# Graph attention over a dense adjacency matrix: the packed adjacency bits run four halves ahead of the masks instead of three

## The edit

`LEAD` goes from 3 to 4. ScalarE signs both pieces of a fifth half (the first of supertile 2) ahead of its loop, and copies the pack and the bits of the fourth half there. TensorE's first granule packs the fourth half, as before, and turns it at its end; its second granule begins with the pack of the fifth half. From there each granule packs the half four further on, and each `step` of ScalarE signs the half five further on. The buffers, the ring and the order of the masks stay.

```diff
-    LEAD = 3
+    LEAD = 4
...
                 copy_bits(2, 1, 0)
                 sign(0, 1, 3)
+                sign(0, 2, 0)
+                copy_pack(3, 1)
+                sign(0, 2, 1)
+                copy_bits(3, 1, 1)
                 for b in range(NB):
                     for i in range(GR):
                         step(b, b % 2, i, first=(b == 0), last=(b == NB - 1))
...
                     pq = (i + LEAD) % 2
                     if c == 0 and not first:
                         pe.wait_ge(acc_copied, b * 6 + 3 * h - 3)
+                    if first and i == 1:
+                        for part in range(2):
+                            pack(packing - 1, 1 - pq, part)
                     sums(b, c, h, 1)
 
                     if within(packing - 1) and not (first and i == 0):
...
                     if i == 0 and not first:
                         end_round(b - 1, 1)
+                    if first and i == 0:
+
+                        packing, pq = packing - 1, 1 - pq
                     if within(packing):
                         for part in range(2):
                             pack(packing, pq, part)
                     weigh_rows(b, c, h).then_inc(granule_done, 1)
+                    if first and i == 0:
+                        turn(packing, pq)
```

## What the kernel has to compute

```python
h  = relu(layernorm(x))                       # (8192, 64)
Wh = h @ W
e  = (Wh @ a_src)[:, None] + (Wh @ a_dst)[None, :]
e  = where(e > 0, e, 0.2 * e)
scores = where(adj > 0, e, -9e15)
out = x + elu(softmax(scores, axis=1) @ Wh)
```

## Baseline

| | before |
|---|---|
| median of 3 runs | 770.02 us (769.82 to 770.67) |
| the profiled execution | 768.41 us, span 766.7 us |
| TensorE matmuls busy | 707.1 us, 92% |
| VectorE busy | 701.3 us, 91% |
| ScalarE busy | 693.3 us, 90% |
| DMA, mean over the span | 364 GB/s |
| one signs pass on ScalarE (L405), 128 of them | 3705 ns |
| one pack copy (L412), one bits copy (L418), 64 of each | 671 ns, 589 ns |

### Its profile

One profiled execution on the slowest core, in us unless ns is written; L12 is line 12 of the kernel. 1 busy time (PEld: TensorE's weight loads), 2 busy tenths in 40 slices (PEclk: granted clock), 3 DMA queues, 4 the chain that ended last, 5 costly groups with the idle time before them and its releaser, 6 DMA issues. The chain is left out here.

```text
span 766.7 us, 14443 instructions
## 1 busy us (share of the span) xinstructions
PE 707.1 (92%) x5828; PEld 337.1 (44%) x5828; DVE 701.3 (91%) x1219; ACT 693.3 (90%) x453; POOL 46.0 (6%) x54
## 2 busy tenths in 40 slices
PE   2668988999999999999999999999999999999996
PEld 2533333454445444554445444554445444554433
DVE  4899999799998999899998999899998999899982
ACT  3999989899999999999999999999999999999812
POOL 2200000000000003000020003000000003000100
PEclk9987999999999999999999999999999999999998
DMA  9989998999999999999999999999999999999100
GB/s 248 420 333 397 394 384 327 395 343 390 378 409 421 397 406 400 406 408 391 396 411 421 385 409 405 408 408 392 400 409 420 383 406 406 409 406 393 50 1 16
DMA packets 46868, 279.46 MB, mean 364 GB/s; under 512 B 12048, under 2 KB 12176, under 8 KB 14032
## 3 DMA queue, kind: packets, MB, share of 16 engines
q1 hardware_dynamic: 44448, 270.84, 88.7%
q0 software_dynamic: 2208, 7.60, 2.7%
q10 hardware_dynamic: 144, 0.07, 0.0%
HBM read 276.33 MB, written 2.16 MB: 363 GB/s over the span
## 5 line engine op out<-in xcount | busy, mean ns | idle before, releaser
L405 ACT ACTIVATE signs<-ring,sc 128x4096 fp8e4<-128x4096 int32 x128 | 474.3, 3705 | 17.1 <-issue 17.0
L991 PE MATMUL bank<-masks,feat 128*128 128x512 fp8e4 x2048 | 468.0, 382 | 21.7 <-DVE masks L724 18.1
L991 PEld LDWEIGHTS bank<-masks,feat 128*128 128x128 f16 x2048 | 193.9, 98 | 266.8 <-issue 57.5
L697 DVE TENSOR_SCALAR below<-rows,neg_d 128x1024 uint8<-128x1024 f32 x416 | 280.0, 750 | 3.4
L724 DVE SCALAR_TENSOR_TENSOR masks<-nibbles,below 128x512 int32<-128x512 int32 x256 | 159.5, 684 | 8.1 <-ACT below L471 7.7
L730 DVE SCALAR_TENSOR_TENSOR masks<-nibbles,masks 128x512 int32<-128x512 int32 x256 | 159.2, 682 | 0.0
L1002 PE MATMUL bank<-masks,den_w 128*2 128x512 fp8e4 x2048 | 121.6, 379 | 0.0
L471 ACT ACTIVATE below<-rows,sd 128x1024 int8<-128x1024 f32 x96 | 106.6, 1147 | 0.2 <-DMA rows<-sd_rows 0.2
L1002 PEld LDWEIGHTS bank<-masks,den_w 128*2 128x2 f16 x2048 | 47.8, 84 | 61.9 <-issue 1.0
L916 PE MATMUL bank<-signs,weigh 128*32 128x512 fp8e4 x1024 | 68.2, 385 | 6.7 <-ACT signs L405 3.8
L418 ACT ACTIVATE bits<-bank 128x512 uint16<-128x512 uint16 x64 | 37.7, 589 | 9.3 <-PE bank L926 9.3
(11 more groups left out here) (126 smaller groups left out, 218.7 us busy)
## 6 DMA issues: line engine op xcount, KB each, us to landing
ring<-in_adj SPq DMA_DIRECT2D x128, 2048.0 KB, 11.2
rows<-sd_rows POOLq DMA_DIRECT2D x7, 512.0 KB, 11.3
feat<-in_x SPq DMA_DIRECT2D x4, 512.0 KB, 5.5
big<-in_x POOLq DMA_DIRECT2D x8, 256.0 KB, 11.8
out_x<-big POOLq DMA_DIRECT2D x7, 256.0 KB, 8.1
out_x<-big SPq DMA_DIRECT2D x2, 128.0 KB, 2.7
sd_rows<-sdT ACTq DMA_DIRECT2D x1, 64.0 KB, 7.3
w<-in_L_gnn_W SPq DMA_DIRECT2D x2, 16.0 KB, 3.1
```

The lines of the kernel that those rows point to most:

```text
L405: nc.scalar.activation(signs_p[:, s % 2], slots[:, s], ACT.Sign, bias=minus_half, saturate=False).then_inc(signed, 1)
L697: ins = nc.vector.tensor_scalar(below8[:, below0(c) + t, :], s_rows[:, n], neg_d[:, j:j + 1], 120.0, ALU.is_le, ALU.mult)
L991: ins = nc.tensor.matmul(acc[k][h][:, :], feats[:, k, tile_of(c, t), :], masks8[:, h, k, t, :], start=(c == 0 and t == 0), stop=(c == NC - ...
```

## On the chip

Change in run time: +1.5%.

The kernel with the change takes 782.26 us (median of 4 runs, 780.56 to 782.81), the kernel before beside it 770.11 us; the ratio is 1.0153, with a 95% interval of 1.0136 to 1.0171. It is slower by 12.15 us, inside the predicted range and 2.4 us above the predicted time. The profiled executions differ by as much: spans of 778.9 and 766.7 us.

A forecast was written before the change was run, and what follows sets the result against it. After the start no single engine bounds the kernel: TensorE and ScalarE pace each other. 770.0 + 10.4 (start) - 0.5 (given back) = 779.9 us, 8 in 10 between 774.5 and 783.0 us; slower 0.84.

The forecast's parts named there:

- The delay at the start: At the start, the moved signs and copies make ScalarE's first comparisons begin at about 79.5 us, 10.4 us later.
- TensorE's held second half: At the start, TensorE holds its second half back for the extra signs, so it too is late by about 10.4 us.
- the longer lead returns next to nothing: VectorE's 20.2 us of waits for bits look removable, but masks would wait for ScalarE's comparison instead, to nearly the same moment.
- The 0.5 us given back: After the start, bits coming a half earlier return only 0.5 us, as the masks' 0.44 us wait for the comparison remains.
- the rival: Masks really freed: TensorE's 12.4 us of waits and some 2 us of pairing elsewhere go, giving 766.0 us; faster 0.10.
- The end: Four halves instead of three follow the last pack, but VectorE's masks set the pace there; nothing added to the sum.

## Afterwards

### Why the prediction was right, and where it missed

The change made the kernel slower by 12.15 us (770.11 to 782.26 us), and that was forecast: 779.9 us, with 774.5 to 783.0 us as the range. The main cause is the one forecast: ScalarE does one more half of signs and copies before it makes the comparisons that the masks need. These came 10.62 us later, 8.26 us for that work and 1.96 us for a wait for TensorE's pack ahead of it. ScalarE is busy 97% of the steady part, and nothing there makes the delay up: every mask from the third half on is late by some 10.3 us, and the masks end the run. The sum fell short by 2.4 us: 1.66 us of slow clock that it did not have, and 0.5 us of gain that did not come. That the time still lies in the range, 0.7 us below its end, is owed to the range's width.

- **The delay at the start, forecast 10.4 us: right.** The prediction had ScalarE begin the extra signs when TensorE's pack let it, at 71.1 us, and its first comparisons at 79.5 us; they came at 71.49 and 79.75 us, against 69.13 us for the comparisons before. The third half's masks moved from 82.70 to 93.31 us, 10.25 us more than the first half's masks had moved. When a kernel started as before and took the extra half only at half 34 of 64, its masks fell back by 10.34 us there and it took 780.73 us: the price is not something of the start. It is ScalarE's time for the extra half, 8.3 us at either place, and its wait ahead of that, 1.96 us at the start and 2.41 us in the middle.
- **That TensorE's held second half is a part of it: not needed.** The prediction named this hold beside ScalarE's comparisons. With packs and turns moved behind the sums of the second half, these sums began 4.5 us earlier, the third half's masks waited 7.37 us for ScalarE as with the change, and the kernel took 781.11 us, 1.0154 times the kernel before, where the change itself has 1.0153. TensorE's waits for ScalarE were only moved by this, as they follow from the same delay.
- **That the longer lead returns next to nothing: right, and for the reason given.** VectorE's wait for bits fell from 20.7 us to nothing, and the wait of the masks for ScalarE's comparison rose from 7.7 to 36.4 us. The comparison stands behind a bits copy in ScalarE's order; at one supertile the bits were unpacked at 419.86 us and the masks began at 422.60 us, when the comparison that followed the next bits copy was done. ScalarE ran what stood ahead of the comparison first, though the masks had no use for it. The Trainium skill, PSUM — Partial Sum Buffer, section "Engine vs sequencer instructions", calls ScalarE's queue a strict FIFO; the trace agrees, with the comparison at 421.23 us, 0.48 us behind the start of that copy. That this order is what kept the lead from returning anything shows when the comparison is moved ahead of the copy: 48 of the 64 halves then took 519.24 us with the lead of three and 514.40 us with the lead of four, where with the comparison in its place they took 516.62 and 516.66 us.
- **The 0.5 us given back: not there.** The distance between the two kernels' masks was 10.61 us at the third half and 10.64 us at the last; between halves 24 and 53 (counted from 0) it stayed within 10.30 to 10.32 us. Removing a wait that another one stands right behind returned nothing.
- **That the rival would win if the masks were really freed: it would not have, by far.** The prediction priced the rival, the masks freed, at 14.4 us of gain and 766.0 us; 2 us of this, for pairing elsewhere, came from no row, and no run shows them. With the lead of four and the comparison moved ahead of the bits copy, TensorE's 11.7 us of waits for masks did vanish, but the kernel took 774.05 us: TensorE then waited 8.2 us for pack copies and ScalarE 8.5 us for packs, and the 48 halves went by only 2.2 us faster than in the kernel before (514.40 against 516.62 us). The sum of a wait's rows was no measure of what its removal is worth: from 200 to 700 us TensorE, ScalarE and VectorE are busy 98%, 97% and 95% of the time in both kernels.
- **The end: the step that missed.** The prediction said that the longer tail costs nothing, since VectorE's masks set the pace there. They did, but TensorE, with one pack and one turn less among its last granules, waited 2.91 us for them instead of 1.81 us, and came back with a granted clock of 0.50, the lower of its two levels (1.2 GHz), where the kernel before came back at 1.00 (2.4 GHz). The next 32 matmuls took 8.73 us instead of 7.07 us: 1.66 us. Together with 10.64 us of late masks this makes 12.3 us, and the spans are 12.2 us apart. The Trainium skill, TensorE: Matmul & The Clock Gate, section "What's actually happening", says that an idle array falls back to 1.2 GHz; these rows agree, and the term could have been looked for behind TensorE's wait near the end.

What stays open: how much of the delay a better order at the start could avoid. With the comparisons of supertile 1 ahead of the extra signs, and TensorE's packs and turns moved as above, the kernel took 776.81 us, about 4 us less than the change's ratio gives, and the masks were late by 0.62 us in supertile 1 and by 6.6 us from supertile 2 on. Of what came back, 1.5 us is ScalarE's wait for TensorE's pack (0.50 us in place of 1.96 us), and 2.3 us is time that the comparisons of supertile 2 had to spare in the kernel before. Other orders were not tried.

### What to carry to other kernels

In this kernel a longer lead cost one unit of the work that is pulled ahead, once, on the engine that does it, and that engine's wait for the input of the unit; an order in which the next consumer has time to spare takes some of this back. Such a lead pays only if the waits that it removes are the last gate of what waits. Look for what stands behind the wait in the consumer's list and in the producer's order: here a 0.44 us wait for a comparison, right behind a 2.21 us wait for bits, told that removing the larger one alone brings nothing. Where several engines are some 95% busy, price a removed wait by what the next gate leaves, not by its sum.

### What the runs showed of the hardware

An idle stretch of 2.91 us was followed by a granted clock of 0.50, one of 1.81 us at the same place was not. Both kernels with the lead of three waited those 1.81 us and took 7.07 us for the 32 matmuls behind them. All four kernels with the longer lead and the comparison behind the bits copy had that 2.91 us wait and then 8.5 to 8.8 us for the 32 matmuls; the one with the longer lead and the comparison moved had no such wait, and took 7.08 us.

The steady part repeats itself closely: in separate executions of four kernels with different starts and the same order behind them, the masks kept their distance within 0.4 us over 600 us, and mostly to 0.01 us from one half to the next.
